# Folding for the small attention done between the last steps of the state-space layer; expert tiles without signalling drains, their weights copied two tiles ahead

## The edit

The folding moves out of phase 3. Its VectorE and TensorE parts become functions (`fold_norms`, `fold_bias`, `fold_router`, `fold_context`) that are called in phase 2 between the mixing, the decays, the transposition and the steps `q` (the router's part in TensorE after step 2 and in VectorE after step 3, the last part after steps 5 and 6). `bv_all` and `be2_all` get places in the arena of their own (columns 10640 and 10768). In the expert tiles VectorE copies weights and biases for tile t + 2, where it did for t + 1; the two drains that signalled `f_w` and `f_y` are gone and the last instruction signals itself; a drain that signals nothing stands ahead of each tile's register load.

```diff
--- before.py
+++ after.py
@@ -370,7 +370,8 @@
         vals = room(4, HEADS, 2 * DK)
         turned = room(2, P)
         qT, n2, ctxT = room(2, P), room(2, P), room(2, P)
-        scaled, bv_all, be2_all = room(2, P), room(P), room(P)
+        scaled = room(2, P)
+        bv_all, be2_all = arena[:, 10640:10640 + P], arena[:, 10768:10768 + P]
         rinv2, shifted = room(2, P), room(P)
         aoT, ctx_biasT = be2_all, bv_all
         assert used[0] <= raw_end
@@ -1260,51 +1261,63 @@
                     last.then_inc(c_added, 1)
 
             run_groups(dve, states, groups + 1, peeled=4)
+            dve.tensor_copy(named[:, :, P].bitcast(I32), const("token_number"))
+            dve.tensor_copy(be2_all, be2_col.broadcast_to([P, P]))
+            dve.drain().then_inc(d_prep_dve, 1)
+
+            def fold_norms():
+                dve.wait_ge(d_prep_pe, 1)
+                dve.tensor_tensor(qkv_b, qkv_b, D[:, 0:3], ALU.add)
+                dve.tensor_tensor(router_b, router_b, D[:, 8:16], ALU.add)
+                for w, scale in ((aq, g1_col), (ak, g1_col), (av, g1_col), (router_w, g2_col)):
+                    dve.tensor_scalar(w, w, scale, None, ALU.mult)
+                dve.drain()
+                dve.tensor_copy(bv_all, bv_col.broadcast_to([P, P]))
+                dve.tensor_scalar(bq_neg, bq_col, -DK ** -0.5, None, ALU.mult)
+                dve.drain().then_inc(d_prep_dve, 1)
+
+            def fold_bias():
+                dve.wait_ge(d_prep_pe, 2)
+                dve.tensor_tensor(ctx_bias, D[:, 64:64 + P], bo, ALU.add)
+                dve.tensor_copy(aoT, D[:, 192:192 + P])
+                dve.tensor_copy(router_sum, D[:, 16:16 + MOE_E])
+                dve.drain().then_inc(d_prep_dve, 1)
+
+            def fold_router():
+                dve.wait_ge(d_prep_pe, 3)
+                dve.tensor_copy(ctx_biasT, E[:, 0:P])
+                dve.tensor_copy(ao_router[:, P:P + MOE_E], D[:, 24:24 + MOE_E])
+                dve.drain().then_inc(d_prep_dve, 1)
+
+            def fold_context():
+                dve.wait_ge(d_prep_pe, 4)
+                dve.tensor_copy(router_ctx, D[:, 32:32 + MOE_E])
+                dve.drain().then_inc(d_prep_dve, 1)
 
             nh = 8 * nb
             for h in range(2):
                 dve.wait_ge(c_pe, 5 + h)
                 dve.tensor_copy(zm.rearrange("p n b -> p (n b)")[:, nh * h:nh * h + nh], A[h][:, 0:nh])
             dve.drain().then_inc(c_dve, 1)
+            fold_norms()
             for h in range(2):
                 dve.wait_ge(c_pe, 7 + h)
                 dve.tensor_copy(hb[:, :, 8 * h:8 * h + 8].rearrange("p b n -> p n b"), B[h][:, 0:nh].rearrange("p (n b) -> p n b", b=nb))
             dve.drain().then_inc(c_dve, 1)
+            fold_bias()
             for q in range(nb // 8):
                 for h in range(2):
                     dve.wait_ge(c_pe, 10 + 2 * q + h)
                     rows = H[:, 8 * q + 4 * h:8 * q + 4 * h + 4, :]
                     dve.tensor_tensor(rows, rows, (A, B)[q % 2][h][:].rearrange("p (b d) -> p b d", b=4), ALU.add).then_inc(c_added, 1)
+                if q == 3:
+                    fold_router()
+                if q == 6:
+                    fold_context()
             finish(dve, 2)
 
 
             enter(dve, 3)
-            dve.tensor_copy(named[:, :, P].bitcast(I32), const("token_number"))
-            dve.tensor_copy(be2_all, be2_col.broadcast_to([P, P]))
-            dve.drain().then_inc(d_prep_dve, 1)
-
-            dve.wait_ge(d_prep_pe, 1)
-            dve.tensor_tensor(qkv_b, qkv_b, D[:, 0:3], ALU.add)
-            dve.tensor_tensor(router_b, router_b, D[:, 8:16], ALU.add)
-            for w, scale in ((aq, g1_col), (ak, g1_col), (av, g1_col), (router_w, g2_col)):
-                dve.tensor_scalar(w, w, scale, None, ALU.mult)
-            dve.drain()
-            dve.tensor_copy(bv_all, bv_col.broadcast_to([P, P]))
-            dve.tensor_scalar(bq_neg, bq_col, -DK ** -0.5, None, ALU.mult)
-            dve.drain().then_inc(d_prep_dve, 1)
-            dve.wait_ge(d_prep_pe, 2)
-            dve.tensor_tensor(ctx_bias, D[:, 64:64 + P], bo, ALU.add)
-            dve.tensor_copy(aoT, D[:, 192:192 + P])
-            dve.tensor_copy(router_sum, D[:, 16:16 + MOE_E])
-            dve.drain().then_inc(d_prep_dve, 1)
-            dve.wait_ge(d_prep_pe, 3)
-            dve.tensor_copy(ctx_biasT, E[:, 0:P])
-            dve.tensor_copy(ao_router[:, P:P + MOE_E], D[:, 24:24 + MOE_E])
-            dve.drain().then_inc(d_prep_dve, 1)
-            dve.wait_ge(d_prep_pe, 4)
-            dve.tensor_copy(router_ctx, D[:, 32:32 + MOE_E])
-            dve.drain().then_inc(d_prep_dve, 1)
-
             def attend(j, par):
                 def largest(h):
                     m = slice(4 * h, 4 * h + 4)
@@ -1364,20 +1377,19 @@
 
             def tile(i, k):
                 t = 4 * i + k
-                if ontile(t + 1):
-                    m = (k + 1) % 4
-                    e = dve.value_load(table_i[0:1, at(t + 1)], min_val=0, max_val=MOE_E - 1)
-                    wait(dve, f_g, t - 2)
+                if ontile(t + 2):
+                    m = (k + 2) % 4
+                    dve.drain()
+                    e = dve.value_load(table_i[0:1, at(t + 2)], min_val=0, max_val=MOE_E - 1)
+                    wait(dve, f_g, t - 1)
                     dve.tensor_copy(tile_w1[:, m, :].unsqueeze(1), w1[:, at(e), :])
                     dve.tensor_copy(tile_b1[:, m, :], b1[:, at(e * MOE_C, MOE_C)])
-                    dve.tensor_copy(tile_b2[:, m, :].unsqueeze(1), b2[:, at(e), :])
-                    dve.drain().then_inc(f_w, 1)
+                    dve.tensor_copy(tile_b2[:, m, :].unsqueeze(1), b2[:, at(e), :]).then_inc(f_w, 1)
                 if ontile(t - 1):
                     n = (k - 1) % 4
                     wait(dve, f_out[n], 16 * (i + (k - 1) // 4))
                     wait(dve, f_d, t)
-                    dve.tensor_tensor(tile_y[:, n, :], C[(k - 1) % 2][:, 0:P], tile_b2[:, n, :], ALU.add)
-                    dve.drain().then_inc(f_y, 1)
+                    dve.tensor_tensor(tile_y[:, n, :], C[(k - 1) % 2][:, 0:P], tile_b2[:, n, :], ALU.add).then_inc(f_y, 1)
                 if ontile(t + 1):
                     m = (k + 1) % 4
                     wait(dve, f_out[m], 16 * (i + (k + 1) // 4))
@@ -1748,17 +1760,41 @@
                                          start=True, stop=True)
                     last.then_inc(cz_done, 1)
 
+            def fold_norms():
+                pe.wait_ge(dw_in, 6 * 16)
+                pe.wait_ge(d_prep_dve, 1)
+                for k, w in enumerate((aq, ak, av)):
+                    pe.matmul(D[:, k:k + 1], w, be1_col, start=True, stop=True)
+                pe.matmul(D[:, 8:8 + MOE_E], be2_all, router_w, start=True, stop=True).then_inc(d_prep_pe, 1)
+
+            def fold_bias():
+                pe.wait_ge(d_prep_dve, 2)
+                pe.matmul(D[:, 64:64 + P], bv_all, ao, start=True, stop=True)
+                pe.matmul(D[:, 16:16 + MOE_E], const("ones"), router_w, start=True, stop=True)
+                pe.transpose(D[:, 192:192 + P], ao, ident).then_inc(d_prep_pe, 1)
+
+            def fold_router():
+                pe.wait_ge(d_prep_dve, 3)
+                pe.matmul(D[:, 24:24 + MOE_E], aoT, router_w, start=True, stop=True)
+                pe.transpose(E[:, 0:P], ctx_bias, ident).then_inc(d_prep_pe, 1)
+
+            def fold_context():
+                pe.wait_ge(d_prep_dve, 4)
+                pe.matmul(D[:, 32:32 + MOE_E], ctx_biasT, router_w, start=True, stop=True).then_inc(d_prep_pe, 1)
+
             run_groups(pe, states, groups + 1, peeled=4)
             nh = 8 * nb
             pe.wait_ge(cz_evac, groups)
             for h in range(2):
                 pe.matmul(A[h][:, 0:nh], mixer, zs.rearrange("p n b -> p (n b)")[:, nh * h:nh * h + nh], start=True,
                           stop=True).then_inc(c_pe, 1)
+            fold_norms()
             pe.wait_ge(c_dve, 5)
             for n in range(STATES):
                 last = pe.matmul(B[n // 8][:, (n % 8) * nb:(n % 8) * nb + nb], decays[:, n, :], zm[:, n, :], start=True, stop=True)
                 if n % 8 == 7:
                     last.then_inc(c_pe, 1)
+            fold_bias()
             pe.wait_ge(c_dve, 6)
             for q in range(nb // 8):
                 last = pe.transpose(C[q // 4][:, (q % 4) * P:(q % 4) * P + P], hb[:, 8 * q:8 * q + 8, :].rearrange("p b n -> p (b n)"), ident)
@@ -1770,26 +1806,14 @@
                         pe.wait_ge(c_added, groups + 2 * (q - 2) + h + 1)
                     pe.matmul((A, B)[q % 2][h][:], hT[:, q, :], back8.rearrange("p b d -> p (b d)")[:, 512 * h:512 * h + 512],
                               start=True, stop=True).then_inc(c_pe, 1)
+                if q == 2:
+                    fold_router()
+                if q == 5:
+                    fold_context()
             finish(pe, 2)
 
 
             enter(pe, 3)
```

(16 more changed lines are left out.)

## The computation

```python
def _moe(xf, router_w, router_b, w1, b1, w2, b2):
    probs = jax.nn.softmax(xf @ router_w + router_b, axis=-1)
    _, topk_idx = jax.lax.top_k(probs, TOP_K)
    capacity = int(np.ceil(T * CAPACITY_FACTOR / N_EXPERTS))
    out = jnp.zeros_like(xf)
    for i in range(N_EXPERTS):
        mask = (topk_idx == i).any(-1)
        pos = jnp.where(mask, tok, T)
        sel = jnp.sort(pos)[:capacity]
        xi = xf[jnp.minimum(sel, T - 1)]
        hi = jax.nn.gelu(xi @ w1[i] + b1[i], approximate=False)
        yi = hi @ w2[i] + b2[i]
        out = out.at[sel].set(yi, mode='drop')
    return out

h = _layernorm(x, ln1_g, ln1_b)
q = (h @ wq + bq).reshape(B, S, N_HEADS, dk)      # k and v alike
scores = jnp.einsum('bqhd,bkhd->bhqk', q, k) / np.sqrt(dk)
attn = jax.nn.softmax(scores, axis=-1)
ctx = jnp.einsum('bhqk,bkhd->bqhd', attn, v).reshape(B, S, D)
x = x + ctx @ wo + bo
h2 = _layernorm(x, ln2_g, ln2_b)
return x + _moe(h2.reshape(-1, D), router_w, router_b, w1, b1, w2, b2).reshape(B, S, D)
```

## Where the time went without the edit

| what | value |
|---|---|
| time, median of 2 runs | 1825.27 us |
| the profiled execution: its own time / span of its trace | 1825.89 / 1824.1 us |
| mean granted TensorE clock of the core | 0.938 of full |
| busy share: PE / DVE / ACT / POOL | 88% / 71% / 63% / 52% |
| chain that ended last, shares: PE / DVE / issue / DVEq | 63% / 10% / 9% / 6% |

### One profiled run, no edit

One profiled execution on the slowest core, in us unless ns is written; L12 is line 12 of the kernel. 1 busy time (PEld: TensorE's weight loads), 2 busy tenths in 40 slices (PEclk: granted clock), 3 DMA queues, 4 the chain that ended last, 5 costly groups with the idle time before them and its releaser, 6 DMA issues.

```text
span 1824.1 us, 43570 instructions
## 1 busy us (share of the span) xinstructions
PE 1601.3 (88%) x10639; PEld 1341.8 (74%) x10640; DVE 1301.1 (71%) x3796; ACT 1150.1 (63%) x3804; POOL 953.4 (52%) x1774
## 2 busy tenths in 40 slices
PE   3999999999999968999999998789999991428887
PEld 2999999999999956776777776467777771318776
DVE  6788888888888865767777677568888875514544
ACT  0666666666666655777777774169999991025554
POOL 2455555555555522555555552047767763756555
PEclk8999999999999977999999999979999996559999
DMA  7900001000000100000000000000000003113330
GB/s 223 143 0 0 0 0 46 0 0 0 0 0 0 33 1 1 1 1 0 0 0 0 0 1 0 1 2 18 11 12 17 11 18 108 43 28 51 50 44 17
DMA packets 58342, 40.16 MB, mean 22 GB/s; under 512 B 10642, under 2 KB 54064, under 8 KB 58056
## 3 DMA queue, kind: packets, MB, share of 16 engines
q1 hardware_dynamic: 46008, 33.24, 8.3%
q0 software_dynamic: 12272, 6.22, 2.5%
HBM read 22.00 MB, written 20.11 MB: 23 GB/s over the span
## 4 chain that ended last, share of the span: by engine, by line
PE 63%; DVE 10%; issue 9%; DVEq 6%; ACT 5%; POOLq 3%; POOL 2%; SPq 1%; DMA 1%; ACTq 0%
PE bank L289 20%; PE bank L1815 7%; PE bank L1611 6%; PE bank L1635 6%; PE bank L1603 6%; PE bank L1835 3%; PE bank L1643 3%; ACT bank L1473 3%; DVE parts L1183 3%; PE bank L1827 2%; DVEq L1369 2%; DVEq L1374 2%; POOL sorted_x L723 1%; PE bank L1821 1%; POOLq L319 1%
## 5 line engine op out<-in xcount | busy, mean ns | idle before, releaser
L289 PE MATMUL bank<-parts 128*128 128x512 f32 x2304 | 599.3, 406 | 18.4 <-DVE parts L1183 4.5
L289 PEld LDWEIGHTS bank<-parts 128*128 128x128 f32 x2304 | 417.8, 190 | 145.0 <-DVE parts L1183 61.3
L636 POOL TENSOR_TENSOR parts<-arena,parts 128x512 fp32r<-128x512 f32 x128 | 164.6, 1286 | 196.9 <-ACT parts L1466 196.9
L1407 ACT ACTIVATE arena<-bank,small 128x128 f32<-128x128 f32 x512 | 179.9, 378 | 82.9 <-DVE small L1094 82.9
L1473 ACT ACTIVATE bank<-bank,vecT 128x512 f32<-128x512 f32 x256 | 169.5, 662 | 97.6 <-PE bank L289 96.3
L1516 ACT ACTIVATE arena<-bank,small 128x128 f32<-128x128 f32 x512 | 179.5, 385 | 2.2 <-DVE small L1313 2.2
L735 POOL DMA_INDIRECT out<-arena x71 | 109.7, 1546 | 82.2 <-DVE arena L1385 78.8
L1215 DVE TENSOR_TENSOR bank<-bank,arena 128x512 f32<-128x512 f32 x128 | 89.3, 698 | 81.3 <-ACT bank L1473 81.3
L1414 ACT ACTIVATE arena<-bank 128x512 f32<-128x512 f32 x128 | 76.5, 597 | 112.1 <-PE bank L289 107.2
L1570 ACT ACTIVATE arena<-bank,arena 128x128 f32<-128x128 f32 x284 | 81.0, 368 | 84.2 <-PE bank L1873 84.2
L1815 PE MATMUL bank<-arena 64*128 64x256 f32 x512 | 130.1, 410 | 1.1 <-ACT arena L1516 1.0
(11 more groups left out here) (371 smaller groups left out, 3602.9 us busy)
## 6 DMA issues: line engine op xcount, KB each, us to landing
sorted_x<-empty SPq DMA_DIRECT2D x1, 6772.5 KB, 62.4
arena<-sorted_x SPq DMA_DIRECT2D x71, 64.5 KB, 1.8
out<-big SPq DMA_DIRECT2D x16, 256.0 KB, 2.3
wide<-ids_rows SPq DMA_DIRECT2D x3, 896.0 KB, 11.0
big<-in_L_ffn_w SPq DMA_DIRECT2D x1, 2048.0 KB, 9.3
con<-in_constants SPq DMA_DIRECT2D x1, 1685.5 KB, 7.1
out<-arena POOLq DMA_INDIRECT x71
sorted_x<-wide,arena POOLq DMA_INDIRECT x64, 2.3
```

The costliest lines, as they stand in the source:

```text
L289: last = eng.matmul(dst, lhs[a], rhs[b], start=start and k == 0, stop=stop and k == 2)
L636: pool.tensor_tensor(hid_lo[:, c % 4], hid[:, (c // 2) % 2], hid_hi[:, c % 4].bitcast(F32), ALU.subtract).then_inc(lo_even, 1)
L1407: last = act.activation(prob[:, c, :], C[h][:, k * P:k * P + P], ACT.Exp, bias=negm[:, c:c + 1], scale=SCALE, accum_out=rsum[:, c:c + 1])
```

## Expected

The prediction took TensorE's own work, about 2.35 us a tile, to become the expert tiles' bound once its wait for the weights went. 18 us from the tiles and 5 net from the folding made 23: 1802 us, range 1792 to 1813.

## Measured

Faster: a run takes 2.3% less time than it did.

The changed kernel takes 1782.53 us (median of 2 runs, 1781.88 to 1783.17) against 1825.27 us: 42.7 us less, a ratio of 0.9767 with a 95% interval of 0.9752 to 0.9783. The prediction was 1802 us, with a range of 1792 to 1813.

What follows compares the result with a forecast made beforehand.

Steps and rivals of the forecast that it cites:

- The folding: Moved into phase 2's steps q: 6.9 us between last addition and first attention statistics nearly all out, about 1.6 in, net 5.
- the tiles' term: Expert tiles: 18 us less, by taking out TensorE's wait for the signal that the weights are copied.
- VectorE's turn: Expert tiles: two signalling drains give back some 0.4 of 2.6 us, one silent drain returns; about 2.3 us or less.
- the ring: Expert tiles, from the follow-up forecasts: weights, product, output, weights; a copy only one tile ahead keeps this round of waits closed.
- I count 18 us: Expert tiles: TensorE's drain wait of 17.8 us goes, its own work of about 2.35 us a tile becomes the bound.
- The silent drain: Expert tiles, ahead of VectorE's register load: the one drain that comes back, estimated at 0.1 to 0.2 us.
- The forecast of the other side: Expert tiles: VectorE stays the bound, silent drain costs 0.2 us a tile more, 14 us, eating folding's 5: 1834 us.
- The reading that the earlier copy removes TensorE's wait: Expert tiles: copies two tiles ahead end TensorE's wait for the weights' drain, 17.8 of 19.5 us idle.
- as long as VectorE keeps up: Expert tiles: condition for TensorE's wait to go; VectorE's turn was put at about 2.3 us or less against TensorE's 2.35.
- What goes in: Steps q, where TensorE never rests: the router's parts, 0.60 and 0.45 us, and one more product, 0.60; about 1.6 us.

## Review

### Why the prediction was wrong

The prediction was 23 us less, 18 from the tiles and 5 from the folding: 1802 us, in a range of 1792 to 1813, with a chance of 0.04 for more than 2% faster. Measured were 1782.53 us, 42.7 us or 2.3% less. The sign, the place and the order of the two halves were right; the tiles' term was little more than half of what the tiles gave, and that alone carries the time out of the range.

- **The main cause of the outcome is the removal of two signalling drains from VectorE's turn in the expert tiles, with the copy two tiles ahead opening the ring behind it.** Changing the tiles alone gave 32.5 us. Putting one drain back into the finished kernel cost 19.2 us (1786.43 to 1805.66 us). Changing the drains alone gave 18.9 us, copying two tiles ahead alone 1.5 us (within the interval of nothing), both 32.5 us. The other drain was not put back alone; its removal, with the silent drain's cost taken off, is estimated at 0.16 us a tile (2.49 us a tile with both drains and the copy two ahead, 2.33 us with only the weights' drain).
- **The step that failed: "I count 18 us".** It took TensorE's idle time of 17.8 us behind the weights' signal for all that could come out, because "TensorE's own work, about 2.35 us a tile once its idle time is taken off, becomes the bound". TensorE's work is 1.89 to 1.90 us a tile: that is its distance from one transpose to the next wherever nothing holds it in the changed kernel, and the trace of the kernel before has it too, in its first tiles (1638.43 to 1640.32 us). Busy time in the kernel before was not work time: the eight recorded products took 1.16 us there behind each wait and 1.06 us in an unbroken stream, and 1.00 to 1.09 us passed from the first product of one group to the first of the next, against 0.90 us. The transpose stood alone before the wait, 0.47 us from its start to the first product, of which 0.18 us are idle; in the stream it is 0.10 us. About 0.45 us a tile of what was booked as work (2.35 - 1.90) went with the wait.
- **VectorE's turn was mis-sized too.** The prediction gave the two drains 0.4 us, the gaps of 0.2 us behind each. The first drain's larger cost was not a gap: it kept the addition from starting during the copy ahead of it. From the last copy's start to the addition's start it took 0.69 us with the drain and 0.14 us without. The second took 0.28 us, from addition to token copy 0.48 us with it and 0.20 us in the shortest turns without. In all VectorE's turn fell from the predicted starting point of 2.6 us (2.61 as the mean of four tiles) to 2.02 us, not to 2.3.
- **The silent drain** was estimated at 0.1 to 0.2 us and measured at 0.17 us (0.89 to 1.06 us from the token copy to the next tile's first copy; the 1.06 us stand as well in the kernel with the drains changed alone, where that copy waits for no other engine). The forecast of the other side, in which it outweighs the two that went, did not come.
- **The reading that the earlier copy removes TensorE's wait** was wrong as a mechanism: copied two tiles ahead with the drains kept, TensorE still idles 19.0 us where it idled 19.5, because VectorE at 2.49 us a tile is the slower of the two. The prediction had set the condition "as long as VectorE keeps up", and it rested on the drains: it did not hold with them and holds without them.
- **The folding** was put at 5 us net and gave 6.8 us alone (1825.7 to 1818.95 us, by the interval 5.5 to 10.6). The 6.9 us that come out were right: 0.14 us of them stay. What goes in was put at 1.6 us, the full length of the router's products; the rhythm of the additions in the steps q shows what they cost: 1.14 us instead of 0.86 us from one addition to the next behind the first part (1165.23 to 1166.37 us) and 1.08 us behind the second, about 0.5 us together. The products put in cost less than their recorded lengths.
- **What was in no term: TensorE's clock.** At the start of the state-space layer's last steps and of the attention, the granted clock is in most traces at its lower level, 1.2 GHz, for a stretch that differs between executions of the same program (in the first 3 us of these steps below full in six of eight traces). The first measurement of the change (1782.53 us) has a trace with the full clock of 2.4 GHz from the first of these steps on, a second one (1786.43 us) a trace with half of it in the first 3 us and already in the 3 us ahead of them, and 0.69 against 0.98 in 9 us of the attention's start. The two traces are 5 us apart in these two places. That the timed executions differ for the same reason is argued, but their mean granted clocks on record follow their times: 1781.88 us at 0.941, 1783.17 at 0.940, 1784.35 and 1784.91 at 0.939, 1787.95 and 1788.19 at 0.938. The 2.3 us that the attention seemed to give in the first trace fit this too: no other trace has less than 435.1 us for that stretch, against its 434.1. With 6.8 and 32.5 us for the halves, 39.3 us in all, the second measurement (38.0 us) is nearer to what to expect, and the first carries some 3 to 4 us of luck. Without it too, 1786 us would have been outside the range.

What bounds the tiles now was read and not tested: at 2.05 us a tile they are above TensorE's 1.90. In the steady part one distance in four is 2.25 to 2.50 us, the others mostly 1.89 to 2.2. In VectorE's turn the largest piece left is the 1.06 us from the token copy to the next weights, in which the silent drain and the register load stand. And the chain of the changed kernel runs through GpSimd's issue of the addition into `out` and its landing before the token buffer is free (start us, length us, what):

```profile
1670.14 3.24 DMA out<-arena
1673.50 0.06 DVE arena L1397
```

### What to carry to other kernels

Where an engine waits for a signal, look first at the producer's turn from start to start: if it is as long as the whole period, a deeper queue gives next to nothing (1.5 us here) until the turn is shorter, and then it can give much (13.6 us). A drain between short instructions cost their overlap here as well as the gap behind it, so let the last instruction signal itself. The silent drain ahead of the register load stood in every kernel from which a signalling one was taken; whether it is needed was not tested. Idle time is not the most that a removed wait gives: here 19.5 us of idle time went and the stage became 33.1 us shorter. What is left when the wait is gone is the distance between two starts in a stretch that nothing holds, and it could be read before the change, in the first tiles: 1.89 us against a mean of 2.53, over 70 distances at most 45 us.

### What the runs showed of the hardware

- One explicit drain with a signal behind a copy of 128x128 float32 on VectorE cost 0.27 us a tile or more and 19.2 us over 71 tiles. The Trainium skill, page "VectorE: DVE Perf Modes", section "The DRAIN you can't avoid", says that the next operation does not start until the pipe is empty, that a semaphore behind each operation costs nothing extra, and sends the reader to another section for instructions that start earlier. That instructions start earlier is what the traces here show: without the drain the addition starts 0.14 us after the start of a copy that is recorded for 0.30 us. No run here compares an instruction that signals with one that does not; the addition starts 0.14 us behind a copy that signals itself, so the dear part is the explicit drain.
- The clock differs between executions of one program at the same place: 1.00 and 0.50 of the full clock from 1160 to 1163 us. The same skill, page "TensorE: Matmul & The Clock Gate", section "Part 1: The HAM clock gate", says of the number of slow products at the start of a kernel that "it's run-variable"; the two traces of the changed kernel show the same in its middle, with 8 and 4 recorded products in those 3 us. A gain of a few microseconds next to such a place needs a second measurement.
- Work that fills TensorE's short gaps did not by itself hold the clock up: with the folding moved alone, its products stood in the same gaps and the clock was 0.51 from 1160 to 1163 us, right behind them.
